# GpSimd's scatters by destination as a loop over groups, through a ring of copies

### What does this kernel compute?

```python
def _edge_gat(x, edge_index, edge_attr, W, W_edge, att_src, att_dst, att_edge, bias, gamma, beta):
    ...
    h = (x @ W).reshape(n, H, C)
    a_src = (h * att_src[None]).sum(-1)
    a_dst = (h * att_dst[None]).sum(-1)
    ...
    alpha = a_src[src] + a_dst[dst] + a_edge
    alpha = jax.nn.leaky_relu(alpha, NEG_SLOPE)
    amax = jax.lax.stop_gradient(jax.ops.segment_max(alpha, dst, num_segments=n))
    ex = jnp.exp(alpha - amax[dst])
    denom = jax.ops.segment_sum(ex, dst, num_segments=n)
    att = ex / (denom[dst] + 1e-16)
    msg = h[src] * att[:, :, None]
    out = jax.ops.segment_sum(msg, dst, num_segments=n).reshape(n, H * C) + bias
    ...

x = _layernorm(x + _L0_gnn_ref(...), axis=-1)   # attention
x = _layernorm(x + _L1_gnn_ref(...), axis=-1)   # two convolutions
x = _layernorm(x + _L2_gnn_ref(...), axis=-1)   # neighbour mean
x = _layernorm(x + _L3_gnn_ref(...), axis=-1)   # sums by source
```

### Which lines change?

GpSimd's part of the second half of `front` no longer scatters from `dst_slots` and `records`. For each group of four columns it copies the four columns of slots and of records into its own tiles, `own_slots` and `own_records`, which hold two groups, waits for the second copy, and scatters from there. The first two groups are straight code, the other 96 a loop of 48 rounds of two groups. Before a half of the ring is written again, GpSimd waits until the four scatters of its last use have landed (`group_landed`, one semaphore for each half). The lanes serve only the 25 scatters of node rows, with 25 semaphores in place of 32.

```diff
-        lanes = Lanes(s, "by_dst", 32)
+        lanes = Lanes(s, "nodes", NT)
+        group_landed = [s.sem(f"group_landed{h}") for h in range(2)]
+        own_copied, issued = s.sem("own_copied"), s.sem("issued")
+        assert GROUPS % 2 == 0
...
+            own_slots, own_records = two.sb("own_slots", [P, 2, G], I32), two.sb("own_records", [P, 2, G, REC])
...
-                    for g in range(GROUPS):
-                        pool.wait_ge(logit_ready, g + 1)
-                        pool.wait_ge(slotted, g + 1)
-                        for j in range(g * G, (g + 1) * G):
-                            sem = lanes.next(pool)
-                            pool.indirect_dma_start(by_dst, bass.IndirectOffsetOnAxis(dst_slots[:, j:j + 1], 0),
-                                                    records[:, j, :], None).then_inc(sem, 16)
+
+                    def group(g, h, again):
+
+                        if again:
+
+                            pool.wait_ge(group_landed[h], g * (G * 8))
+                        pool.wait_ge(slotted, g + (h + 1))
+                        pool.tensor_copy(own_slots[:, h, :], col(dst_slots, g * G + h * G, G))
+                        pool.wait_ge(logit_ready, g + (h + 1))
+                        pool.tensor_copy(own_records[:, h, :, :], col(records, g * G + h * G, G)).then_inc(own_copied, 1)
+                        pool.wait_ge(own_copied, g + (h + 1))
+                        pool.sem_inc(issued, 1)
+                        for n in range(G):
+                            pool.indirect_dma_start(by_dst, bass.IndirectOffsetOnAxis(own_slots[:, h, n:n + 1], 0),
+                                                    own_records[:, h, n, :], None).then_inc(group_landed[h], 16)
+
+                    for h in range(2):
+                        group(0, h, False)
+                    with pool.Fori(1, GROUPS // 2) as i:
+                        for h in range(2):
+                            group(i * 2, h, True)
+                    for h in range(2):
+                        pool.wait_ge(group_landed[h], GROUPS // 2 * G * 16)
                     lanes.end(pool)
```

### What does the profiler show before the change?

The page is one execution under the profiler, slowest core; times in us unless marked ns, Lnnn a source line. Parts: engine busy times, 40 slices in busy tenths (PEclk is TensorE's granted clock), DMA queues, the critical chain, the costliest instruction groups (busy, mean ns, idle before and its releaser), DMA issues. The chain is left out here.

```text
span 4138.6 us, 61917 instructions
## 1 busy us (share of the span) xinstructions
PE 3185.2 (77%) x11552; PEld 1463.9 (35%) x11552; DVE 2812.5 (68%) x6786; ACT 849.8 (21%) x2383; POOL 2924.3 (71%) x3047
## 2 busy tenths in 40 slices
PE   7678810799997579888588887948888791888878
PEld 6455500455553433333233333422222240222224
DVE  9798913898997745555555554848777662777766
ACT  1122200677776600000000000410000050000004
POOL 8777777677775667777677776767777675777750
PEclk9899955899999865555555665979999995999999
DMA  4222101677772433333533333327777612777763
GB/s 138 85 91 94 56 9 35 224 209 209 209 209 61 162 90 105 105 105 105 131 105 105 105 105 83 90 60 210 210 209 210 179 64 73 210 210 209 210 177 115
DMA packets 219870, 555.52 MB, mean 134 GB/s; under 512 B 65386, under 2 KB 73202, under 8 KB 219440
## 3 DMA queue, kind: packets, MB, share of 16 engines
q0 software_dynamic: 165664, 438.90, 37.9%
q1 hardware_dynamic: 54112, 115.44, 8.3%
HBM read 507.95 MB, written 46.19 MB: 134 GB/s over the span
## 5 line engine op out<-in xcount | busy, mean ns | idle before, releaser
L1341 PE MATMUL g_part<-g_rows,g_hot 128*128 128x256 f32 (+1 forms) x3328 | 1809.8, 643 | 482.9 <-DVE g_hot L1305 245.1
L1326 DVE TENSOR_TENSOR k_acc<-k_acc,g_part 128x256 f32 (+1 forms) x1664 | 922.6, 554 | 593.2 <-PE g_part L1341 574.7
L1341 PEld LDWEIGHTS g_part<-g_rows,g_hot 128*128 128x128 f32 x3328 | 643.9, 240 | 1648.5 <-DVE g_hot L1305 999.7
L1298 POOL DMA_INDIRECT g_rows<-x,g_index x832 | 787.5, 947 | 288.7 <-PE g_part L1341 222.5
L1305 DVE TENSOR_SCALAR g_hot<-k_columns,k_rec 128x128 f32<-128x128 f32 x1254 | 452.0, 361 | 130.5 <-PE g_part L1341 69.5
L1096 PE MATMUL at_part<-at_rows,at_hot 128*128 128x512 f32 x832 | 458.0, 635 | 47.8 <-DVE at_hot L1108 18.2
L1061 POOL DMA_INDIRECT at_rows<-h_table,at_index x416 | 394.8, 949 | 139.8 <-issue 63.0
L1298 POOL DMA_INDIRECT g_rows<-x_scaled_w,g_index x416 | 393.6, 946 | 135.8 <-issue 108.5
L1298 POOL DMA_INDIRECT g_rows<-hidden_scaled,g_index x416 | 393.5, 946 | 131.2 <-issue 103.9
L633 POOL DMA_INDIRECT edges_by_dst<-fr_records,f_dst_slots x392 | 376.9, 961 | 119.5 <-issue 118.6
L1078 ACT ACTIVATE at_rows<-at_rows,gat_att 128x128 f32<-128x128 f32 x1248 | 408.5, 391 | 122.7 <-DMA at_rows<-h_table,at_index 116.3
(11 more groups left out here) (336 smaller groups left out, 3336.0 us busy)
## 6 DMA issues: line engine op xcount, KB each, us to landing
f_rows<-low_rows SPq DMA_DIRECT2D x28, 896.0 KB
x<-n_out SPq DMA_DIRECT2D x75, 256.0 KB, 2.4
g_rows<-x,g_index POOLq DMA_INDIRECT x832, 3.7
n_x<-x SPq DMA_DIRECT2D x50, 256.0 KB, 2.8
at_rows<-h_table,at_index POOLq DMA_INDIRECT x416, 3.7
g_rows<-x_scaled_w,g_index POOLq DMA_INDIRECT x416, 2.7
g_rows<-hidden_scaled,g_index POOLq DMA_INDIRECT x416, 2.7
f_x_in<-in_x SPq DMA_DIRECT2D x25, 256.0 KB, 2.8
```

The lines of the kernel that those rows point to most:

```text
L1298: pool.indirect_dma_start(rows[:, n, :], None, table, bass.IndirectOffsetOnAxis(index[:, h, n:n + 1], 0)).then_inc(gathered[n], 16)
L1326: dve.tensor_tensor(here, here, part[n % RING][:, 0:width].unsqueeze(1), ALU.add).then_inc(added, 1)
L1341: pe.matmul(part[u % RING][:, 0:width], hot[:, u % RING, :], rows[:, u % BT, :], start=True, stop=True).then_inc(summed, 1)
```

### How long did it take before?

| | |
|---|---|
| Time before, median of 3 | 4138.04 us (4137.6 to 4140.34) |
| The profiled execution's own time | 4140.44 us |
| Its span | 4138.6 us |
| TensorE (PE) busy | 3185.2 us, 77% |
| VectorE (DVE) busy | 2812.5 us, 68% |
| ScalarE (ACT) busy | 849.8 us, 21% |
| GpSimd (POOL) busy | 2924.3 us, 71% |
| Mean granted TensorE clock | 0.822 |

### What was expected?

GpSimd's back-to-back scatters were taken to bound the kernel where the change acts; 98 groups at about 0.92 us add 90 us, nothing later takes it back, giving 4228 us, range 4212 to 4254.

### Did it help?

Change in run time: +2.2%.

The changed kernel takes 4230.26 us (median of 8 runs, 4227.05 to 4233.3) against 4138.65 us (median of 8), a ratio of 1.0222 (95% interval 1.021 to 1.0233). The profiled execution has a span of 4229.4 us, 90.8 us over the span before.

What follows compares the result with a forecast made beforehand.

Steps and rivals of the forecast that it cites:

- Bound and path: Scatters by destination: GpSimd bounds the stage, VectorE finishes near 533 us; anything added per group moves everything behind it.
- The price of a group: Two copies and the wait at each of 98 group borders: mean about 0.92 us, 90 us in all.
- the main term: Group border: 1.14 us in place of 0.30, read from the next stage; 0.84 us per group, 82 us in all.
- Dearer beside a busy VectorE: While VectorE works, some two thirds of the stage: 1.4 us added per group of seven, raising the mean to 0.92.
- VectorE may be slowed a little: VectorE's part of the stage: GpSimd's copies may slow it a little, but it has 120 us of slack.
- The ring's wait costs nothing: Before reusing a ring slot: no cost, as reuse comes over 5 us later and landings take 2 to 3 us.
- The rival: Scatter issue shrinks from 0.30 to 0.08 us, saving 86 us; about 4130 us. No own chance; faster 2%, same 2%.

### Why was the prediction right?

The prediction was 4228 us (4212 to 4254) for the changed kernel, and it took 4230.26 us against 4138.65 before.

**The main cause.** GpSimd's scatters are the path through this stage, and the change made GpSimd copy each group and wait for the end of the copy before it may scatter: 1.13 us from one scatter's end to the next's start at each of 98 group borders, in place of 0.30 us. Four runs show it. With the loop written out and the copies kept the kernel took 4229.87 us, so the loop is not the cause. With the same loop and ring but the copies made by ScalarE it took 4157.35 us (before, on the same chip: 4140.48). With GpSimd's copies kept but made in the middle of the group before, in a ring of four, so that GpSimd need not stand still for their end, it took 4165.39 us (the same before). With the kernel before, but with the changed kernel's two semaphores and waits for landing, it took 4145.17 us against 4138.0, so the ring without copies holds a few microseconds only.

**Bound and path: right.** The prediction said that VectorE is done near 533 us, so that whatever a group adds on GpSimd moves the next stage and everything behind it. The last scatter ended 92.7 us later, the next stage opened 90.1 us later, the span grew by 90.8 us. Nothing later took it back.

**The price of a group: the main term right, the sum in part by luck.** The prediction took 0.84 us per group from the scatters by source of the next stage, which already ran through such a ring; here the usual border grew by 0.83 us. It raised the mean to 0.92 for the time in which VectorE is busy, which makes 90 us, and the next stage did open 90.1 us later. The parts differ. From the end of the last node scatter to the end of the last scatter by destination GpSimd took 589.1 us in place of 496.4, 92.7 us more. By the rows, 48.6 us are idle time behind the copies beyond the usual gap, 5.4 us three stalls (together the growth of the idle time from 119.5 to 173.5 us), 2.8 us longer scatters, and 35.9 us the copies' own time, which is what the rest leaves. Without the stalls that is 0.89 us per group, so 0.92 was 3 us too much in all; the stalls, 5.4 us, were missing; and the stage closed 2.7 us sooner, which was missing too. The three offset each other.

These rows tell when GpSimd was idle and when busy, and not what each part costs. With the copies kept and only the standing still for their end avoided, the gap around them was 0.51 us in place of 0.30. So the wait costs 0.62 us of the 0.83, and the copies 0.21.

**Dearer beside a busy VectorE: right in kind, too large, and read from the wrong piece.** The prediction compared 10.22 us for a group of seven scatters by source with 8.8 us, and took the 1.4 us between them as the copies beside a busy VectorE. But 0.48 us of it is the first scatter of that group, which took 1.44 us in place of 0.96, and the gap with the copies was 1.15 us there, 0.85 more than usual. In the changed kernel the gap at a border was 1.18 us on average from 155 to 520 us and 1.13 us after 530. The copies of records took 238 ns on average from 160 to 520 us, with VectorE at work, and 210 ns from 530 to 740 us without it; those of slots 204 and 195 ns:

```profile
L641 POOL COPY f_own_records<-fr_records 128x32 f32 (+1 forms) x60 | 14.3, 238 | 0.0
L639 POOL COPY f_own_slots<-f_dst_slots 128x4 int32 (+1 forms) x60 | 12.2, 204 | 0.2
```

```profile
L641 POOL COPY f_own_records<-fr_records 128x32 f32 x36 | 7.5, 210 | 0.0
L639 POOL COPY f_own_slots<-f_dst_slots 128x4 int32 x36 | 7.0, 195 | 0.1
```

The Trainium skill, "SBUF — State Buffer", section "SBUF: two separate sides", states that VectorE in some of its modes and GpSimd exclude each other from a shared pair of ports for a whole instruction. The trace agrees in direction: 37 ns more for the two copies of a group. That the ports are the reason is not shown.

**"VectorE may be slowed a little": no slowing shows.** In the profiled execution VectorE finished its part at 524.7 us, 8.4 us sooner than before. That is one execution each, and not much can be built on it: with the loop written out it finished at 530.8 us, and in two kernels with hardly a copy or none, at 530.6 and 529.6. In the changed kernel VectorE's 178 16-bit comparisons from 160 to 520 us took 358 ns on average and not 385, which is 4.8 us, while GpSimd issued 239 scatters beside them in place of 285; with the loop written out they took 358 ns too, and in the loop without the copies, with the old pace of scatters, 382 ns.

**"The ring's wait costs nothing": right for the landing, but stalls came with the ring.** In the changed kernel GpSimd waited for landing three times, 0.3 us each, which is the usual gap. What the prediction left out are three stalls of 2.04 to 2.19 us with "issue" as the reason, 5.4 us beyond the usual gap. Such a stall could be found in the trace of the kernel before, once, among the scatters by source, which also go through a ring of two with two semaphores:

```profile
2725.39 0.96 POOL L194 DMA_INDIRECT edges_by_src<-n_sc_rec,n_sc_row  x1 [2.20 <-issue]
```

The straight kernel without copies, but with two semaphores and waits for the landing of the group before last, took 4145.17 us against 4138.0. It has three stalls of 1.67 to 2.21 us and three waits for landing, 2.6 us together. There a landing did hold GpSimd: the prediction looked at the median landing, 2.1 us by the trace before, and the longest was 6.6 us.

**The rival: refuted.** It said that loop and fewer lanes might shrink each scatter's 0.30 us of issue to 0.08, for a time of about 4130 us. The gap inside a group is still 0.30 us, in the loop and written out. Its sum does not come out either: with 90 us for the copies it gives 4138 + 90 - 86 = 4142 us. The Trainium skill, "Runtime: NRT & Kernel Launch", section "Instruction fetch mechanics", names the opposite danger, a fetch stall at a taken branch whose target is not in the window of code at hand. Here no such stall shows: 4230.26 us with 48 rounds of the loop, 4229.87 us without.

### What carries over to other kernels?

Where an engine issues DMAs back to back and sets the pace, a small copy on that same engine can cost far more than its 0.2 us: here the two copies of a group cost 0.21 us, and standing still for their end before the DMA that reads them 0.62 us. Two ways out were measured. One is to make the copies so far ahead of their reader that their end need not be waited for, with a ring deep enough that no landing holds them: a ring of two brought back 38 of the 92 us, a ring of four 67. The other is to put them on another engine, which brought back 75 us; look then at what else that engine does, as its waits for landing reach whoever waits for it. If another part of the same kernel already runs in the form that a change brings in, read the price there: here it gave 0.84 us, where the copies' own time gives 0.34.

### What did the runs show that was not expected?

- Small copies partly hide in the gap between two scatters: with their end not waited for, two copies of 0.2 us each lengthened a gap of 0.30 us to 0.51 us only.
- In the kernels that counted their scatters by destination on two semaphores, GpSimd stood still three times for 1.66 to 2.39 us before the same scatters, the first behind 113 of them and the others 112 apart (at 328.6, 497.0 and 664.5 us in the changed kernel). The reason given is "issue", but for one stall of the kernel with the copies in mid-group and a ring of two, where it is VectorE. With 32 lanes, and with four semaphores in the ring of four, these scatters had none. The scatters by source, on two semaphores each, had one of 2.20 us in the kernel before and one of 2.19 us in the changed one. The cause stays open: written-out code has the stalls too, so the loop is not it, and code without copies has them, so the copies are not it.
- The time from the last scatter's end to the next stage was 7.2 us in the kernels with two landing semaphores, 9.2 us with four and 9.9 us with 32 lanes. Whether the number of waits or of semaphores sets it was not tried apart.
- Where most records were left unwritten, so that by the code nearly all gathers used the same index, those of the first layer took 9.9 us to land and not 3.7, and the whole kernel took 652 us more, though as many bytes were moved (555.5 MB). That the repeated row is the reason was read from this, and not tried by itself.
